# Another order of TensorE's products in a four-layer graph network: transpositions and float32 products grouped

**Profiler page.** How to read it: one execution, slowest core, us unless ns; L and a number is a source line. 1 busy time by engine, 2 the same in 40 slices (tenths; PEclk the granted TensorE clock), 3 DMA queues, 4 the chain that set the end, 5 groups by cost and what they waited for, 6 DMA issues and landing times.

```text
span 1294.5 us, 26946 instructions
## 1 busy us (share of the span) xinstructions
PE 1226.0 (95%) x8668; PEld 1129.9 (87%) x8668; DVE 1145.1 (88%) x3106; ACT 843.0 (65%) x1734; POOL 616.4 (48%) x686
## 2 busy tenths in 40 slices
PE   2999999999999999999999999999999999999665
PEld 2988999999999999999999999999999999998555
DVE  6588999999999999999999999999999999988763
ACT  1556667677676766777667676766767767676442
POOL 4344445544544455455445545544555454444421
PEclk9999999999999999999999999999999999999877
DMA  4010001111100011111001111100011100000000
GB/s 150 1 50 25 9 26 34 34 34 34 34 16 19 34 33 34 34 34 34 9 26 34 34 34 34 34 10 26 34 34 34 33 34 26 4 23 17 9 9 17
DMA packets 19289, 38.29 MB, mean 30 GB/s; under 512 B 2256, under 2 KB 2256, under 8 KB 19024
## 3 DMA queue, kind: packets, MB, share of 16 engines
q1 hardware_dynamic: 19152, 36.57, 8.4%
HBM read 28.18 MB, written 8.39 MB: 28 GB/s over the span
## 4 chain that ended last, share of the span: by engine, by line
PE 83%; DVE 9%; issue 5%; ACT 1%; DMA 1%; POOL 0%; DVEq 0%; SPq 0%; POOLq 0%; ACTq 0%
PE bank L372 23%; PE bank L384 18%; PE bank L385 17%; PE bank L386 17%; PE bank L378 4%; PE bank L592 2%; DVE perceptron L1161 2%; PE bank L667 1%; DVE hom L1137 1%; DVE h0n L973 1%; DVE silu L1172 1%; DMA rows<-in_rows_dram 1%; DVE hom L1132 1%; DVE norm_stats L961 1%; DVE mix L1154 1%
## 5 line engine op out<-in xcount | busy, mean ns | idle before, releaser
L1358 POOL TENSOR_TENSOR h_less_n<-h,candidate 128x512 f32<-128x512 f32 x32 | 41.1, 1286 | 329.6 <-ACT candidate L918 329.6
L384 PE MATMUL bank<-c_hi,weights_hi 128*128 128x256 f32 (+1 forms) x544 | 163.6, 301 | 0.0
L386 PE MATMUL bank<-c_hi,weights_lo 128*128 128x256 f32 (+1 forms) x544 | 156.5, 288 | 0.0
L385 PE MATMUL bank<-c_lo,weights_hi 128*128 128x256 f32 (+1 forms) x544 | 156.1, 287 | 0.0
L372 PEld LDWEIGHTS bank<-weights,silu 128*128 128x128 f32 x1024 | 127.5, 200 | 24.8 <-DVE silu L1172 22.2
L372 PE MATMUL bank<-weights,silu 128*128 128x128 f32 x1024 | 133.8, 287 | 9.1 <-DVE silu L1172 7.7
L1275 POOL TENSOR_TENSOR norm_scale<-norm_scale,minus_half 128x4 f32<-128x4 f32 x128 | 133.9, 1046 | 10.7
L1333 POOL TENSOR_TENSOR rms_scale<-mean_square,minus_half 128x4 f32<-128x4 f32 x32 | 33.3, 1041 | 216.7 <-DVE mean_square L1101 216.7
L384 PEld LDWEIGHTS bank<-c_hi,weights_hi 128*128 128x128 f32 x544 | 103.7, 191 | 0.4 <-issue 0.3
L385 PEld LDWEIGHTS bank<-c_lo,weights_hi 128*128 128x128 f32 x544 | 103.2, 190 | 0.1
L386 PEld LDWEIGHTS bank<-c_hi,weights_lo 128*128 128x128 f32 x544 | 103.1, 190 | 0.0
(11 more groups left out here) (225 smaller groups left out, 4344.0 us busy)
## 6 DMA issues: line engine op xcount, KB each, us to landing
x_in<-in_x_dram SPq DMA_DIRECT2D x32, 256.0 KB, 2.7
adj<-in_adj_dram SPq DMA_DIRECT2D x32, 256.0 KB, 3.0
adj_rows<-in_adj_rows_dram SPq DMA_DIRECT2D x32, 256.0 KB, 3.7
out_dram<-result SPq DMA_DIRECT2D x32, 256.0 KB, 2.0
perceptron<-in_split_dram SPq DMA_DIRECT2D x1, 1088.0 KB, 10.2
perceptron<-in_split_dram SPq DMA_DIRECT2D x1, 944.0 KB, 5.2
weights<-in_weights_dram SPq DMA_DIRECT2D x1, 640.0 KB, 6.3
rows<-in_rows_dram SPq DMA_DIRECT2D x1, 256.0 KB, 7.9
```

Source lines behind the costliest of these rows:

```text
L384: pe.matmul(out, a_hi, hi, start=start, stop=False, skip_group_check=True)
L385: pe.matmul(out, a_hi, lo, start=False, stop=False, skip_group_check=True)
L386: return pe.matmul(out, a_lo, hi, start=False, stop=stop, skip_group_check=True)
L1358: pool.tensor_tensor(h_less_n[:, :, :], h0[g % 2][:, :, :], candidate[:, :, :], ALU.subtract).then_inc(h_less_n_ready, 1)
```

**Old kernel.**

| | before |
|---|---|
| median of three runs | 1296.66 us |
| profiled execution, its time / span | 1296.33 us / 1294.5 us |
| TensorE products, busy | 1226.0 us, 95% |
| TensorE weight loads, busy | 1129.9 us, 87% |
| VectorE, busy | 1145.1 us, 88% |
| ScalarE, busy | 843.0 us, 65% |
| GpSimd, busy | 616.4 us, 48% |
| chain that ended last | PE 83%, DVE 9%, issue 5%, ACT 1%, DMA 1% |

**Computes.**

```python
h = relu(layernorm(x));  x = x + L0(h, adj)   # convolution over nodes, message passing, GRU
h = relu(layernorm(x));  x = x + L1(h, adj)   # gate * homophilous + (1 - gate) * heterophilous, elu
h = relu(layernorm(x));  x = x + L2(h, adj)   # layer norm, adj @ h, two linear maps, relu
h = relu(layernorm(x));  x = x + L3(h, adj)   # adj @ h + eps h, 128 -> 512, rms norm, silu, 512 -> 128

# in L0
h = relu(bn(conv1d(xc, conv1_w)));  h = bn(conv1d(h, conv2_w, pad=8))     # conv2: 17 taps
x_conv = relu(h + xc)
s = x @ w_se.T + b_se
dist = sq[:, :, None] + sq[:, None, :] - 2 * einsum('bnd,bmd->bnm', s, s)
A = exp(-dist) * mask
msg = relu(x @ w_msg.T + b_msg);  x_nmp = einsum('bnm,bmd->bnd', A, msg)
gi = concat(x_conv, x_nmp) @ w_ih.T + b_ih;  gh = x @ w_hh.T + b_hh       # then the GRU
# in L3
agg = epsilon * x + einsum('bnm,bmd->bnd', adjacency, x)
h = silu(rmsnorm(agg @ W1 + b1));  out = h @ W2 + b2
```

**Modification.** Only TensorE's list changes; no instruction is added or removed, and no other engine's list is touched. The eight even taps that stood behind the transposition of h0n and around that of gru are joined to the first one, ahead of both; the third pair tap stands ahead of the product for agg; the message product moves from between two W1 products to behind the nmp product; at the end of a turn the conv_rel product and the first W2 product stand behind the n and z products instead of between them.

```diff
--- before.py
+++ after.py
@@ -467,7 +467,7 @@
                     odd_conv_taps(bank[6][:, :, 0:HALF + 2], range(0, 8)).then_inc(odd_conv_done, 1)
 
                     if g.past(1): pe.wait_ge(conv_sum_steps, g.steps(2, 1))
-                    even_conv_taps(range(0, 1))
+                    even_conv_taps(range(0, 9)).then_inc(even_conv_done, 1)
                 g = t.A1
                 if g.real:
                     pe.wait_ge(norm0.normed, g.upto())
@@ -483,7 +483,6 @@
                     if t.A1.past(1): pe.wait_ge(left_ready, t.A1.upto(1))
                     if t.A1.past(1): pe.wait_ge(right_ready, t.A1.upto(1))
                     per_graph(bank[7], lambda b: left[:, b, :], lambda b: right[:, b, :]).then_inc(dist_done, 1)
-                    even_conv_taps(range(1, 6))
                 g = t.B1
                 if g.real:
 
@@ -493,11 +492,10 @@
                     turned(bank[5], gru).then_inc(gru_turned, 1)
                 g = t.A2
                 if g.real:
-                    even_conv_taps(range(6, 9)).then_inc(even_conv_done, 1)
 
                     pe.wait_ge(pair_hi_ready, g.upto())
                     pe.wait_ge(pair_lo_ready, g.upto())
-                    pair_conv_taps(range(0, 2))
+                    pair_conv_taps(range(0, 3))
                 g = t.C
                 if g.real:
 
@@ -507,12 +505,16 @@
                     per_graph(bank[1], lambda b: h3[:, b, :], lambda b: adj_eps[:, b, :]).then_inc(agg_done, 1)
                 g = t.A2
                 if g.real:
-                    pair_conv_taps(range(2, 3))
 
                     pe.wait_ge(masked_ready, g.upto())
                     pe.wait_ge(message_ready, g.upto())
                     if g.past(1): pe.wait_ge(n_summed, g.upto(1))
                     per_graph(bank[0], lambda b: message[g % 2][:, b, :], lambda b: masked[:, b, :]).then_inc(nmp_done, 1)
+                g = t.A1
+                if g.real:
+                    pe.wait_ge(h0_ready, g.upto())
+                    pe.wait_ge(h0_ready, g.upto())
+                    per_graph(bank[3], lambda b: h0[g % 2][:, b, :], lambda b: weight("msg")).then_inc(message_done, 1)
                 g = t.A1
                 if g.real:
                     pe.wait_ge(h0_ready, g.upto())
@@ -537,11 +539,6 @@
                     if t.A2.past(0): pe.wait_ge(odd_conv_ready, t.A2.upto())
                     if t.B2.past(1): pe.wait_ge(conv_rel_ready, t.B2.upto(1))
                     split_product(bank[6][:, :, :], "W1", 0 * P, agg_hi[:, :, :], agg_lo[:, :, :]).then_inc(hidden_done[0], 1)
-                g = t.A1
-                if g.real:
-                    pe.wait_ge(h0_ready, g.upto())
-                    pe.wait_ge(h0_ready, g.upto())
-                    per_graph(bank[3], lambda b: h0[g % 2][:, b, :], lambda b: weight("msg")).then_inc(message_done, 1)
                 g = t.C
                 if g.real:
 
@@ -659,14 +656,6 @@
                     pe.wait_ge(x_conv_ready, g.upto())
                     pe.wait_ge(x_conv_lo_ready, g.upto())
                     split_product(bank[5][:, :, :], "ih", 0 * P, x_conv_hi[:, :, :], x_conv_lo[:, :, :], start=False).then_inc(r_done, 1)
-                g = t.B2
-                if g.real:
-
-                    pe.wait_ge(rel_ready, g.upto())
-                    for b in range(PER):
-                        last = pe.matmul((bank[1], bank[6])[b // 2][:, b % 2 * 2 + 1, :], adj[g % 4][:, b, :], rel[:, b, :],
-                                         start=False, stop=True, skip_group_check=True)
-                    last.then_inc(conv_rel_done, 1)
                 g = t.A2
                 if g.real:
 
@@ -676,14 +665,6 @@
                     if t.B1.past(0): pe.wait_ge(f_het_ready, t.B1.upto())
                     pe.wait_ge(nmp_lo_ready, g.upto())
                     split_product(bank[0][:, :, :], "ih", 3 * P + 2 * P, nmp_hi[:, :, :], nmp_lo[:, :, :], stop=False)
-                g = t.C
-                if g.real:
-
-                    pe.wait_ge(silu_ready[0], g.upto())
-                    if t.A2.past(0): pe.wait_ge(tanh_r_ready, t.A2.upto())
-                    if t.B2.past(0): pe.wait_ge(h2_col_ready, t.B2.upto())
-                    if g.past(1): pe.wait_ge(result_ready, g.upto(1))
-                    per_graph(bank[5], lambda b: silu[0][:, b, :], lambda b: weight("W2", P, 0 * P), stop=False)
                 g = t.A2
                 if g.real:
                     pe.wait_ge(x_conv_ready, g.upto())
@@ -692,6 +673,22 @@
                     pe.wait_ge(x_conv_ready, g.upto())
                     pe.wait_ge(x_conv_lo_ready, g.upto())
                     split_product(bank[4][:, :, :], "ih", 1 * P, x_conv_hi[:, :, :], x_conv_lo[:, :, :], start=False).then_inc(z_done, 1)
+                g = t.B2
+                if g.real:
+
+                    pe.wait_ge(rel_ready, g.upto())
+                    for b in range(PER):
+                        last = pe.matmul((bank[1], bank[6])[b // 2][:, b % 2 * 2 + 1, :], adj[g % 4][:, b, :], rel[:, b, :],
+                                         start=False, stop=True, skip_group_check=True)
+                    last.then_inc(conv_rel_done, 1)
+                g = t.C
+                if g.real:
+
+                    pe.wait_ge(silu_ready[0], g.upto())
+                    if t.A2.past(0): pe.wait_ge(tanh_r_ready, t.A2.upto())
+                    if t.B2.past(0): pe.wait_ge(h2_col_ready, t.B2.upto())
+                    if g.past(1): pe.wait_ge(result_ready, g.upto(1))
+                    per_graph(bank[5], lambda b: silu[0][:, b, :], lambda b: weight("W2", P, 0 * P), stop=False)
                 g = t.C
                 if g.real:
                     pe.wait_ge(silu_ready[1], g.upto())
```

**Effect.** The kernel now needs 4.9% more time.

The changed kernel takes 1360.05 us (median of four runs, 1359.52 to 1362.76) against 1296.82 us before: ratio 1.0492, 95% interval 1.0474 to 1.051. It is 63 us slower.

What follows compares the result with a forecast made beforehand. The prediction took TensorE, busy 95% of the span, as the bound; 1.8 + 0.4 - 0.3 = 1.9 us a turn over 29 turns made 55 us, so 1352 us, range 1334 to 1366.

Steps and rivals of the forecast that it cites:

- Nothing to win at the boundaries between kinds of products: On TensorE, a group of four full float32 products holds it about 0.9 us whether an f32r product or another group follows.
- Short waits would go, 0.3 us a turn: On TensorE, short waits such as that for the first silu, 7.7 us in all, can go: about 0.3 us a turn.
- The distance product 2.9 to 3.0 us later, the wait for h3 1.8 us: Eight moved taps delay the distance product 2.9 to 3.0 us; TensorE's product of h3 with adj_eps then waits 1.8 us.
- Another 0.4 us for h1's low part: Behind the h3 product VectorE falls further back than TensorE; estimated 0.4 us more waiting for h1's low part.
- 1.9 us a turn: Net loss of a turn: 1.8 + 0.4 - 0.3 = 1.9 us.
- 29 turns, so 55 us: The net loss of 1.9 us falls in the 29 turns in which both stages are real: 55 us.
- The rival that would have turned the sign: If ScalarE's queue order had misread slack, only the taken waits would count: 1287 us; faster was given 5%.

**Why the prediction was right, and what its range just held.**

The forecast was 1352 us (1334 to 1366), slower; measured were 1360 us, 63 us or 4.9% above the kernel before. The direction and the mechanism held; the sum came out 8 us short, because it left out the turns around the steady ones.

**Main cause.** The change puts eight more taps of the second convolution (24 f32r products, 2.9 us) ahead of the distance product on TensorE. ScalarE, whose list is in order, stands at the exponential of the distances until that product is done, 2.99 us in a steady turn, and h3 (the fourth layer's normalized input), which needs nothing of it, is made behind it. The agg product on TensorE (h3 with the adjacency) needs h3 and has hardly moved in TensorE's list, so TensorE waits 1.80 us for it in every steady turn of 39.33 us (37.43 before). This is shown, not only argued: with the eight taps back and all else of the change kept the kernel took 1293.6 us, 0.4% under the kernel before beside it (1298.5 us), and with the changed order on TensorE kept but h3 made ahead of the exponential on ScalarE it took 1315.9 us. The Trainium skill, page "TensorE: Matmul & The Clock Gate", section "Architectural detail: the array is 16× 32×32, not 1× 128×128", says that ScalarE and VectorE take their instructions strictly in order, while TensorE can draw weight loads ahead; for ScalarE the trace agrees: it was idle until the exponential started at 761.48 us, 2.99 us in all, although the last of h3's inputs, its norm's bias from VectorE, was ready at 759.19 + 0.15 = 759.34 us.

**Step by step.**

- *Nothing to win at the boundaries between kinds of products.* Right, to within what can be read. Three float32 groups side by side started 0.89 us apart and the last held TensorE 0.81 us, plus 0.09 us in the pitch (the time to the next start) of the f32r product behind it (0.32 instead of 0.23 us): 0.90 us, as a group between f32r products had before.
- *Short waits would go, 0.3 us a turn.* Right: in the kernel before, 0.20 us ahead of the first silu product and 0.14 us ahead of the gram product stood in every steady turn, and both are gone. With the eight taps put back and the other moves kept, 0.19 us a turn were left of it: TensorE then ran ahead of h1's low part, which ended at 731.52 us with its first product at 731.62, 0.65 us behind the start of the last pair tap (0.43 us in the kernel before). The reading behind it was wrong, though, and that the size fits is partly luck: the 7.7 us of waits for the first silu, which the forecast spread over the turns, are three waits after 1160 us, when the pipeline drains, and stand in the changed kernel too, 7.7 us again. The 0.20 us showed only in the timeline, from start to start.
- *The distance product 2.9 to 3.0 us later, the wait for h3 1.8 us.* Right. The distance product started 0.80 us behind the first even tap before (718.00 to 718.80) and 3.75 us behind it now (756.63 to 760.38), 2.95 us more; TensorE's wait for h3 is 1.80 us.
- *Another 0.4 us for h1's low part.* Right: the first product that reads it stood 0.33 us later behind its neighbour than before, and its own pitch was 0.07 us longer. The profile calls this wait "issue", but VectorE ended h1's low part at 774.26 + 0.68 = 774.94, and the product started at 775.04:

```profile
774.26 0.68 DVE L1069 TENSOR_TENSOR h_lo<-h,h_hi 128x512 fp32r<-128x512 f32 x1
```

```profile
774.60 0.28 PE L386 MATMUL bank<-pair_hi,pairs_lo 128*128 128x256 f32 x1
775.04 0.36 PE L384 MATMUL bank<-hom_het_hi,h_hi 128*128 128x256 f32 x1 [0.16 <-issue]
```

- *1.9 us a turn.* Right: 39.33 − 37.43 = 1.90 us.
- *29 turns, so 55 us.* This is the term that was mis-sized. It counted the turns in which h3 and the distances are both made, and put the turns around them at nothing. Let a turn be counted from its first odd tap on TensorE, which 32 turns have. Then the 28 steady turns brought 52.9 us, but the turns ahead of them 8.3 us (the fourth such turn starts at 124.31 instead of 115.99 us), and the time from the start of the last such turn to the end 3.1 us (133.5 instead of 130.4 us). Together these make the 64.3 us between the two spans. In the first turns there is no h3 yet. From 41 to 160 us TensorE waited, beside smaller differences, 3.1 us more for the first h1n and 2.1 us for the first masked tiles:

```profile
PE bank L378 <- DVE h1n L970: 5.4, 2, 2.9
PE bank L372 <- POOL masked L1300: 2.1, 3, 1.0
```

Both came from the late distances. GpSimd's masking waits for the exponential, and the scales of the norms, which h1n needs, stand behind the masking in GpSimd's list. The chain of waits of the changed kernel runs that way in its second turn of distances:

```profile
67.87 0.60 ACT masked L741
...
69.84 1.02 POOL deg_scale L1305
...
72.51 1.05 POOL norm_scale L1272
...
74.26 1.28 DVE h1n L970 x3
```

That the loss of the first turns does not go by way of h3 shows in two runs: with h3 made ahead of the exponential the fourth of these turns started as late as in the changed kernel (124.36 us), and with the eight taps back nearly as early as before (116.34 us). What the 3.1 us at the end wait for was not followed up; with the taps back 0.5 us of them were left.

**The rival that would have turned the sign,** slack in ScalarE's list, did not hold at eight taps, but some slack there was: with only four taps moved the kernel took 1313.8 us, 15 us above the kernel before, a quarter of the loss for half of the delay. Nor would the shorter waits alone have brought the 1287 us of that rival: with the eight taps back the kernel gained 0.4%, 5 us.

**What to carry to other kernels.**

When a busy engine's products are regrouped, look first at what each moved product feeds: on an engine that takes its list in order, a late input holds back everything behind it, also work that needs nothing of it. Follow that list to the first item that the busy engine needs back and compare its end with the new place of the consumer; the difference, less the slack, is the loss of each turn, and turns in which the pipeline fills have losses of their own. Where the regrouping has to stay, move the independent item ahead of the one that waits: here that gave back about 46 of 63 us.

**What the runs showed of the hardware that was not expected.**

- A short wait can cost more than itself. In the kernel with only the even taps moved, a 2.0 us wait ahead of the agg product was followed in most steady turns by a fall of the granted clock to the lower of its two levels (1.2 instead of 2.4 GHz), which made the turn 41.1 instead of 39.9 us. In 5 of the 27 full steady turns the same wait left the clock alone, and so did the shorter waits of the changed kernel (1.63 us in the same count) in all of its steady turns.
- The first float32 group behind a wait held TensorE longer than one in a stream: 0.99 instead of 0.89 us to the next group, at full granted clock.
